# Finer patch transfers in a Gabor layer, and column tiles with a shift per phase in two convolution layers

## What was changed

The x tile and the first d tile are each loaded by four transfers, of the partitions y, y+4, y+8, ...; the second d tile still comes in one. In layers 1 and 2 each matmul on 128 x 128 weights becomes four on 128 x 32 columns, one for each phase of the output, each with its own shift of the window; so the tiles are eight of 8 rows x 64 columns, with no tile behind them, and one instruction of 128 x 512 evicts a tile. Layer 2's shifts fit four slots (K2). The loop over tiles on TensorE is written out. The statistics of layer 2's input are taken tile by tile during layer 1's evictions, each one tile late.

```diff
@@ -73,10 +73,9 @@
 
 
 K1 = 9
-K2 = 6
+K2 = 4
 TAPS = 9
-TILES = {1: [(i, 7) for i in range(0, 63, 7)] + [(63, 2)],
-         2: [(i, 8) for i in range(0, 64, 8)] + [(64, 1)]}
+TILES = 8
 PR1, PC1 = HR + 3, WR + 4
 MODES = 16
 TILES0 = 3
@@ -244,10 +243,6 @@
             else:
                 buf, at = HL1, kind * AREA1 * ROW
             return buf[:, at:at + (r1 - r0) * ROW].rearrange("p (r h w) -> p r h w", h=2, w=PADW)[:, :, h, 3:3 + n]
-
-        def bank(i):
-
-            return pc[:, i % 4, :] if i < 8 else py[:, i - 8, :]
 
         def cc(name):
             at, n = CONST_AT[name]
@@ -297,6 +292,7 @@
         group_stat = sem("group_stat")
         x_stat = sem("x_stat")
         x1_stat = sem("x1_stat")
+        x2_stat = sem("x2_stat")
         mag_hi = sem("mag_hi")
         filters_ready = sem("filters_ready")
         y_out = sem("y_out")
@@ -381,7 +377,7 @@
 
         JOBS = [(1, b) for b in range(B)] + [(2, b) for b in range(B)]
 
-        TILES_BEFORE = [sum(len(TILES[layer]) for layer, _ in JOBS[:k]) for k in range(2 * B + 1)]
+        TILES_BEFORE = [TILES * k for k in range(2 * B + 1)]
 
         def reflect(engine, rows, link):
 
@@ -458,14 +454,18 @@
 
                 t = q * CQ + cp
                 sp.wait_ge(conv_done, t * MARKS + (b * NQ * CQ * MARKS + X_IM))
-                src = bass.AP(planes_x, cp * (2 * XPL * PLANE) + q * QRUN + (b * C * XPL * PLANE + LEAD),
-                              [[PLANE, 2 * XPL], [ROW, 8], [1, LOAD]])
-                sp.dma_start(patch[:, buf, 2, 0:LOAD], src).then_inc(x_in[buf], 16)
+                for y in range(4):
+                    src = bass.AP(planes_x, cp * (2 * XPL * PLANE) + q * QRUN + (b * C * XPL * PLANE + LEAD + y * ROW),
+                                  [[PLANE, 2 * XPL], [4 * ROW, 2], [1, LOAD]])
+                    sp.dma_start(patch[y:P:4, buf, 2, 0:LOAD], src).then_inc(x_in[buf], 16)
                 sp.wait_ge(conv_done, t * MARKS + (b * NQ * CQ * MARKS + Y_IM))
-                for img in range(2):
-                    src = bass.AP(planes_d, cp * (2 * DPL * PLANE) + q * QRUN + ((b * C + img) * DPL * PLANE + LEAD),
-                                  [[PLANE, DPL], [ROW, 8], [1, LOAD]])
-                    sp.dma_start(patch[:, buf, img, 0:LOAD], src).then_inc(d_in[buf], 16)
+                for y in range(4):
+                    src = bass.AP(planes_d, cp * (2 * DPL * PLANE) + q * QRUN + (b * C * DPL * PLANE + LEAD + y * ROW),
+                                  [[PLANE, DPL], [4 * ROW, 2], [1, LOAD]])
+                    sp.dma_start(patch[y:P:4, buf, 0, 0:LOAD], src).then_inc(d_in[buf], 16)
+                src = bass.AP(planes_d, cp * (2 * DPL * PLANE) + q * QRUN + ((b * C + 1) * DPL * PLANE + LEAD),
+                              [[PLANE, DPL], [ROW, 8], [1, LOAD]])
+                sp.dma_start(patch[:, buf, 1, 0:LOAD], src).then_inc(d_in[buf], 16)
 
             def group_patches(b, q):
 
@@ -1138,14 +1138,15 @@
 
                 layer, b = JOBS[k]
                 if layer == 2:
-                    ve.wait_ge(tile_out, FREE + TILES_BEFORE[b + 1])
+                    ve.wait_ge(x2_stat, NCH * (b + 1))
+                    link(nc.vector.bn_aggr(mv[:, 0, :], out_stats(b).rearrange("p n s -> p (n s)")))
                 else:
                     if b == 1:
                         ve.wait_ge(x1_part, 2 * NCH)
                     else:
                         ve.wait_ge(x1_done, b - 1)
-                batch_stats(b)
-                aggregate(mv, 1)
+                    batch_stats(b)
+                    aggregate(mv, 1)
                 moments_of(mv, 1)
 
             def normalise(k):
@@ -1193,36 +1194,29 @@
 
                 layer, b = JOBS[k]
                 scale = lscale[:, 0:1] if layer == 1 else kscale[:, b:b + 1]
-                xb = X[:, b * NPIX:(b + 1) * NPIX].rearrange("p (r w) -> p r w", w=WR)
                 for i in range(i0, i1):
-                    w0, n = TILES[layer][i]
                     ve.wait_ge(tile_done, TILES_BEFORE[k] + i + 1)
-                    parts = [(32 * g, 32, g // 2, g % 2) for g in range(4)] if layer == 1 else \
-                        [(64 * a, 64, a, 0) for a in range(2)]
-                    cols = WR + 1 if layer == 1 else WR
-                    acc = bank(i)[:, 0:n * cols].rearrange("p (r w) -> p r w", w=cols)
-                    todo = []
-                    for at, size, a, e in parts:
-                        lo, hi = max(w0 - a, 0), min(w0 + n - a, HR)
-                        if lo < hi:
-                            todo.append((slice(at, at + size), lo, hi, lo + a - w0, e))
-                    for ps, lo, hi, r, e in todo:
-                        last = nc.vector.scalar_tensor_tensor(xb[ps, lo:hi, :], acc[ps, r:r + hi - lo, e:e + WR],
-                                                              scale[ps], xb[ps, lo:hi, :], ALU.mult, ALU.add)
-                    last.then_inc(tile_out, 1)
-                    if layer == 2 and i >= 2:
-
-                        x3_stats(k, i - 2)
-
-            def x3_stats(k, i):
-
-                at = JOBS[k][1] * NPIX + i * CHUNK
-                ve.wait_ge(tile_out, FREE + TILES_BEFORE[k] + i + 2)
-                return nc.vector.bn_stats(bst[:, i, :], X[:, at:at + CHUNK])
+                    xb = X[:, b * NPIX + i * CHUNK:b * NPIX + (i + 1) * CHUNK]
+                    nc.vector.scalar_tensor_tensor(xb, pc[:, i % 4, :], scale, xb, ALU.mult, ALU.add).then_inc(tile_out, 1)
+                    if i > 0:
+                        tile_stats(k, i - 1)
+
+            def out_stats(b):
+
+                return bstx[:, b * NCH:(b + 1) * NCH, :] if b < B - 1 else bst[:, NCH:2 * NCH, :]
+
+            def tile_stats(k, i):
+
+                layer, b = JOBS[k]
+                at = b * NPIX + i * CHUNK
+                ve.wait_ge(tile_out, FREE + TILES_BEFORE[k] + i + 1)
+                ins = nc.vector.bn_stats(out_stats(b)[:, i, :] if layer == 1 else bst[:, i, :], X[:, at:at + CHUNK])
+                if layer == 1:
+                    ins.then_inc(x2_stat, 1)
+                return ins
 
 
             for k in range(2 * B):
-                tiles = len(TILES[JOBS[k][0]])
                 if k == 0:
                     evict(0, 0, 2)
                     finish_norm(INJOB, 1, norm_ready, first=B - 1)
@@ -1231,7 +1225,8 @@
                     normalise(1)
                     x1(2)
                     x1(3)
-                    evict(0, 4, tiles)
+                    evict(0, 4, TILES)
+                    tile_stats(0, NCH - 1)
                     continue
                 following = k + 1 < 2 * B
                 adaptive = following and JOBS[k + 1][0] == 2
@@ -1246,9 +1241,10 @@
                 evict(k, 4, 5)
                 if adaptive:
                     filters(JOBS[k + 1][1])
-                evict(k, 5, tiles)
+                evict(k, 5, TILES)
+                last = tile_stats(k, NCH - 1)
                 if JOBS[k][0] == 2:
-                    link(x3_stats(k, NCH - 1))
+                    link(last)
                     link(nc.vector.bn_aggr(mv3[:, JOBS[k][1], :], bst[:, 0:NCH, :].rearrange("p n s -> p (n s)")))
 
 
@@ -1459,14 +1455,14 @@
 
                 t = i * 2 + at
                 pair, buf = at // 2 + 1, at % 2
-                pe.wait_ge(x_in[buf], i * 16 + 16 * pair)
+                pe.wait_ge(x_in[buf], i * 64 + 64 * pair)
                 pe.wait_ge(c_read, t + 1)
                 nc.tensor.sem_inc(passed, 1)
                 even_pass(buf, 0)
                 pe.wait_ge(square_done, t * TILES0 + 1)
                 nc.tensor.sem_inc(passed, 1)
                 even_pass(buf, 1)
-                pe.wait_ge(d_in[buf], i * 32 + 32 * pair)
+                pe.wait_ge(d_in[buf], i * 80 + 80 * pair)
                 pe.wait_ge(seeded, t * 2 + 1)
                 nc.tensor.sem_inc(passed, 1)
                 difference_pass(buf, 0)
@@ -1503,21 +1499,18 @@
             pe.wait_ge(lw_split, 2)
             nc.tensor.sem_inc(group_sums, 3)
 
-            def window_sum(k, to, row, rows, done=True):
+            def window_sum(k, to, row):
 
                 layer, b = JOBS[k]
-                nx, cols = (3, WR + 1) if layer == 1 else (3, WR)
-                total, mm = 3 * (K1 if layer == 1 else K2), 0
-                for s in range(total // 3):
-                    sy, sx = s // nx, s % nx
-                    if layer == 1:
-                        hi, lo = lwh[:, s, :], lwl[:, s, :]
-                    else:
-                        hi, lo = W2h[:, b % 2, s, :], W2l[:, b % 2, s, :]
+                nx, slots = (3, K1) if layer == 1 else (2, K2)
+                hi, lo = (lwh, lwl) if layer == 1 else (W2h[:, b % 2, :, :], W2l[:, b % 2, :, :])
+                for s in range(slots):
                     for wt, h in ((hi, 0), (hi, 1), (lo, 0)):
-                        last = nc.tensor.matmul(to, wt, PH[:, k % 2, h, bass.ds(row + sy, rows), sx:sx + cols],
```

(35 more changed lines are left out.)

## The computation

```python
x = x + _L0_conv_ref(_gn(x), L0_conv_filters, L0_conv_w1, L0_conv_b1)
x = x + _L1_conv_ref(_gn(x), L1_conv_weight)
x = x + _L2_conv_ref(_gn(x), L2_conv_w1, L2_conv_b1, L2_conv_w2, L2_conv_b2)
x = x + _L3_conv_ref(_gn(x), L3_conv_weights1)
```

```python
# layer 0: 24 complex Gabor filters of 15 x 15 on every channel, magnitudes mixed to 32 channels, normalised
feat = jax.lax.conv_general_dilated(xr, kern, window_strides=(1, 1), padding=[(pad, pad), (pad, pad)], ...)
mag = jnp.sqrt(feat[:, :, :, 0] ** 2 + feat[:, :, :, 1] ** 2)
y = jnp.einsum('oc,bchw->bohw', w1, mag) + b1[None, :, None, None]
...
# layer 1: a dense 5 x 5 convolution, 32 channels to 32, reflected borders
xp = jnp.pad(x, ((0, 0), (0, 0), (p, p), (p, p)), mode='reflect')
...
# layer 2: a 3 x 3 convolution of each channel, its taps made from the image's mean, borders of zeros
pooled = x.mean(axis=(2, 3))
hdn = jax.nn.relu(pooled @ w1 + b1)
kernels = (hdn @ w2 + b2).reshape(b, NK, K, K)
out = lax.conv_general_dilated(xg, wgt, window_strides=(1, 1), padding=[(pad, pad), (pad, pad)],
                               feature_group_count=b * NK, ...)
...
# layer 3: products of the 16 x 16 lowest modes of a Hartley transform
```

## The kernel as it stood

| | before |
|---|---|
| median of 3 runs | 2670.75 us (2670.35 to 2671.34) |
| the profiled execution's own time | 2670.51 us |
| its span | 2668.5 us |
| TensorE (PE) busy | 2516.6 us, 94% |
| VectorE (DVE) busy | 1954.7 us, 73% |
| ScalarE (ACT) busy | 1606.4 us, 60% |
| GpSimd (POOL) busy | 282.5 us, 11% |
| DMA bytes, mean rate | 536.30 MB, 201 GB/s |

### Profiler output for the unedited kernel

The page is one execution under the profiler, slowest core; times in us unless marked ns, Lnnn a source line. Parts: engine busy times, 40 slices in busy tenths (PEclk is TensorE's granted clock), DMA queues, the critical chain, the costliest instruction groups (busy, mean ns, idle before and its releaser), DMA issues.

```text
span 2668.5 us, 166607 instructions
## 1 busy us (share of the span) xinstructions
PE 2516.6 (94%) x73588; PEld 1553.1 (58%) x73588; DVE 1954.7 (73%) x3524; ACT 1606.4 (60%) x2900; POOL 282.5 (11%) x198
## 2 busy tenths in 40 slices
PE   4998899999999999999999999999999799997959
PEld 2554566566666676666666665665566355443524
DVE  6766688777777776777777666768876776887874
ACT  3776677777777777777777777777776311121300
POOL 0100021110100000100000000003300213121020
PEclk9999999999999999999999999999999899998979
DMA  6999999999999999999999999998888200001204
GB/s 207 258 249 257 240 278 298 301 246 221 261 258 261 263 255 234 221 244 262 258 265 261 246 233 236 232 220 201 212 214 223 84 5 1 1 0 52 85 22 173
DMA packets 143982, 536.30 MB, mean 201 GB/s; under 512 B 16256, under 2 KB 17084, under 8 KB 142528
## 3 DMA queue, kind: packets, MB, share of 16 engines
q1 hardware_dynamic: 143712, 535.67, 76.1%
q0 software_dynamic: 224, 0.06, 0.0%
HBM read 467.88 MB, written 67.78 MB: 201 GB/s over the span
## 4 chain that ended last, share of the span: by engine, by line
PE 81%; DVE 8%; DMA 7%; issue 2%; ACT 1%; POOL 1%; SPq 0%; DVEq 0%; ACTq 0%
PE pc L1423 23%; PE pc L1408 16%; PE py L1452 8%; PE pc L1518 8%; PE pn L1439 7%; PE pw L1439 5%; DMA patch<-planes_d 4%; PE pn L1410 3%; PE pw L1410 3%; PE pc L1601 3%; PE pc L1636 2%; DMA X<-xt 2%; DVE X L1210 1%; DVE bst L883 1%; DVE mhl L1011 1%
## 5 line engine op out<-in xcount | busy, mean ns | idle before, releaser
L1423 PE MATMUL pc<-patch,fwx 64*32 64x512 f16 x24576 | 856.6, 381 | 31.2 <-ACT pc L776 15.7
L1003 DVE TENSOR_TENSOR sqr<-sqr,sqi 128x512 f32<-128x512 f32 x768 | 486.4, 688 | 464.0 <-ACT sqi L785 434.9
L1408 PE MATMUL pc<-patch,fwx 64*32 64x512 f16 x12288 | 726.0, 378 | 4.9 <-DMA patch<-planes_x 4.9
L1011 DVE TENSOR_TENSOR mhl<-mag,mhl 128x512 f16<-128x512 f32 x768 | 622.5, 811 | 26.2
L1423 PEld LDWEIGHTS pc<-patch,fwx 64*32 64x32 f16 x24576 | 448.4, 92 | 275.7 <-issue 55.9
L1408 PEld LDWEIGHTS pc<-patch,fwx 64*32 64x32 f16 x12288 | 401.2, 92 | 224.4 <-issue 54.9
L793 ACT ACTIVATE mag<-sqr 128x512 f32<-128x512 f32 x768 | 458.2, 631 | 27.2 <-DVE sqr L1003 27.1
L1439 PE MATMUL pw<-patch,fwx 64*32 64x512 f16 x6144 | 437.9, 383 | 4.2 <-issue 4.2
L1439 PE MATMUL pn<-patch,fwx 64*32 64x512 f16 x6144 | 438.6, 383 | 2.9 <-issue 2.9
L1410 PE MATMUL pn<-patch,fwx 64*32 64x512 f16 x6144 | 389.8, 380 | 0.3 <-issue 0.3
L1410 PE MATMUL pw<-patch,fwx 64*32 64x512 f16 x6144 | 385.8, 377 | 0.0
(11 more groups left out here) (202 smaller groups left out, 2621.7 us busy)
## 6 DMA issues: line engine op xcount, KB each, us to landing
patch<-planes_d SPq DMA_DIRECT2D x512, 545.0 KB, 6.7
patch<-planes_x SPq DMA_DIRECT2D x256, 545.0 KB, 7.4
planes_d<-HL SPq DMA_DIRECT2D x12, 714.0 KB, 8.6
HL<-basis SPq DMA_DIRECT2D x32, 256.0 KB, 2.6
out<-X SPq DMA_DIRECT2D x32, 256.0 KB, 2.1
X<-xt SPq DMA_DIRECT2D x24, 256.0 KB, 11.9
wload<-ibasis SPq DMA_DIRECT2D x6, 1024.0 KB, 8.0
planes_d<-HL SPq DMA_DIRECT2D x16, 374.0 KB, 8.0
```

The costliest lines, as they stand in the source:

```text
L1003: nc.vector.tensor_tensor(sqr[:, p, :], sqr[:, p, :], sqi[:, p, :], ALU.add).then_inc(power_done, 1)
L1011: ins = nc.vector.tensor_tensor(mhl[:, par, 1, ORDER[i], :], mag[:, ORDER[i], :], mhl[:, par, 0, ORDER[i], :], ALU.subtract)
L1408: nc.tensor.matmul(quadrant(re_bank[ri], half, img), fwx[rows, buf, wt, 4 + 2 * kt + ri, :], moving, start=first, stop=kt == wt == 1)
L1423: last = nc.tensor.matmul(quadrant(bank, half, img), fwx[64 * t:64 * t + 64, buf, wt, 2 * kt + ri, :], window(buf, img, t, half, h, 4 * kt ...
```

## A guess before measuring

TensorE was taken to bound the convolution loop, patch transfers close behind, then layers 1 and 2, with gaps while the next image is prepared. Sum: 2671 - 12 (layer 1) - 45 (layer 2) + 3 = 2617 us, range 2588 to 2645.

## Timing with the edit

Faster: a run takes 2.5% less time than it did.

The changed kernel takes 2603.67 us (median of 4 runs, 2600.34 to 2607.08) beside 2670.55 us before: a ratio of 0.9754, 95% interval 0.9736 to 0.9772, so some 66 us less. The profiled execution took 2602.82 us and its span is 2601.0 us.

A forecast was written before the change was run, and what follows sets the result against it.

The forecast's parts named there:

- layer 2 (45): Layer 2: four slots for six make 96 groups, 21 us; three images save 12 us each, the last about 9.
- layer 1 (12): Layer 1: an image's matmuls go from 50 us to 47 if four column tiles run side by side; 12 us saved.
- a deduction of 3: Layers 1 and 2: 3 us added to the forecast time for less regular column tiles.
- the transfers: Convolution loop: same bytes in nine patch transfers instead of three; at best 13 us of waits and some contention; nothing counted.
- the period of an image: Layer 2: time from one image to the next, 39.0 us before, forecast near 27 us with the filters.
- the next image's preparation: Layer 2: statistics, two ScalarE passes of 3.8 us, GpSimd's subtraction of 7.6, beginning about 11 us in, then filters.
- The rival: Convolution loop: more completions stretch each of 256 channel pairs from 7.8 to 8.1 us, costing 77 us; chance of slower 0.06.

## Looking back

### Why the prediction was right, and where its sum was wrong

**The outcome.** The forecast was 2617 us, 54 us less than before, by layer 2 (45), layer 1 (12) and a deduction of 3. The kernel took 2603.7 us. The range was met and the sum came near by luck: the transfers were missing with 25.8 us, and layer 2 was too large by 6 and layer 1 by nearly 7. Had the transfers gained nothing, as forecast, the kernel would have stood near the 2628.9 us that it took with the tiles loaded whole again, also inside the range of 2588 to 2645. The measured 67.5 us of the span are 38.9 in layer 2, 25.8 in the convolution loop, 2.4 in layer 1, and 0.4 around them.

**Layer 2, forecast 45, measured 38.9: right mechanism, size 6 us too large.** The main cause of the measured outcome is that layer 2's shifts fit four slots of weights: they take 96 groups of matmuls an image where six took 144 single ones, eight tiles in 21.3 us instead of 31.4. With two slots of zeros added back the layer took 31 us more and the kernel 2632.7 us. The step that was off is the period of an image, forecast to fall from 39.0 us to near 27, which the next image's preparation would set; it fell to 28.2 and 29.5. The three images with a next one to prepare took 85.9 us (2256.0 to 2341.9) where it was 113.9 (2284.9 to 2398.8): 28.0 saved and not 36. The last saved 10.9 and not 9. TensorE did wait for preparation, but for the filters and not for the low part, whose subtraction on GpSimd ended 4.4 to 4.7 us before them in all three: 10.5 us in three waits. The filters were late because a VectorE product of 128 x 9 elements, 0.23 us when alone, took 6.0 us and ended 0.18 us after GpSimd's subtraction of 128 x 4096. With the subtraction in eight pieces the same product took 0.54 us, and the next six instructions 1.02 us each. In both kernels the instruction of this chain that stood still ended about when the GpSimd instruction under way did (a piece took 1.05 us), so the filters' chain stayed near its length (10.6 us, before 11.2), TensorE's waits for them fell only to 5.2 us, and the kernel took 2608.5 us, no less. Why it stands still is not shown. Not every VectorE instruction does: four small ones just ahead of the product ran beside the subtraction at 0.15 to 0.17 us each.

**Layer 1, forecast 12 less 3, measured 2.4: one price was off.** Each phase at its own shift does make tiles of 512 columns and spares the tenth tile. But the 27 short matmuls of that tile cost 1.54/27 = 0.057 us each (54 matmuls of the two last tiles took 6.83 us, 27 of the full ones 5.29) and not 0.1, which is 4.6 us less to save over four images. The deduction was right in kind and size: a group of four column tiles costs 47.75/216 = 0.221 us where one matmul of 128 columns and 512 pixels costs 31.45/144 = 0.218, 2.3 us in all. So the four column tiles do run side by side, and cost 1% more than the one matmul they replace. The period of an image goes from 49.2 to 48.1 us. The two periods between the second and the fourth image bring 2.2 us; the stretch ahead of them was 0.5 us longer than before and the one behind them 0.7 us shorter, which makes 2.4.

**The transfers, forecast nothing, measured 25.8: the step that failed.** The prediction read TensorE's waits, found 13.2 us for the d patches, took that "and some contention" as the most that could be had, and counted nothing. The waits were the wrong view: they name what ended a wait, and most of what a slow queue cost stood under other names. From 60 to 310 us VectorE waited 28.9 us for image loads (17.6 after). TensorE was busy 80.4 of the 100 us from 200 on, at a granted clock of 0.97 and then 0.90, and after the change 90.6 us, at 1.00 and then 0.93. The chain of waits before, in the stretch where images are loaded, and the same after (start us, length us, what):

```profile
192.56 15.14 DMA X<-xt
...
232.86 10.35 DMA X<-xt
...
270.50 16.60 DMA X<-xt
```

```profile
194.38 7.61 DMA X<-xt
...
258.51 11.99 DMA X<-xt
```

These loads were not changed; their median to landing went from 11.9 to 6.5 us, and it was 11.5 with the patch tiles loaded whole again, so it is the patch transfers on the same queue that held them up. From 200 to 300 us TensorE did 454 more matmuls, at 0.028 us each (100 us for 3624) 12.5 us, about half the gain. With both tiles loaded whole again, and the rest of the change kept, the loop ended at 2057 us again and the kernel took 2628.9 us.

**What about the transfers did it.** Not the source: reading neighbouring rows instead of rows four apart left the kernel at 2606.2 us. And not the smaller size alone: with as many transfers of the same size and the same source, but each to 32 neighbouring partitions, the kernel took 2718.8 us and the loop 105 us more. What differs between this kernel and the changed one is the partitions that each transfer writes: with those four apart a packet takes 176 ns in the mean, with neighbouring ones 213. Why the partitions matter is not shown, nor why a whole tile, which has all of them, is slower too (267 ns for a packet of 512 B and more, where it is 238 with the partitions four apart): no trace shows which partitions an engine writes, no run changed the order inside a whole tile, and what the smaller size adds to the stride is open.

**The rival, 2694 us by more completions on a full queue, did not come.** There were 24,576 more packets under 512 B, and the DMA share from 900 to 1100 us fell from 0.96 to 0.83. The danger was real in another form: with small transfers to neighbouring partitions the same number of packets made it 2718.8 us.

### What to carry to other kernels

When a DMA queue is nearly full, as here at 0.96 of a stretch, price a change of its transfers by packet time and by every load on that queue, and look at the chain of waits in the stretches where other loads run; the waits that name the changed tensor are not a bound (13.2 us here, and 25.8 came). In a strided load ask two things of its pattern: how many planes, or other outermost steps, one transfer reads (with four the DMA digit was 2 and the kernel took 4124.7 us, with 16 the share was 0.99 and it took 2718.8), and how far apart the partitions of one transfer lie (176 ns a packet with those four apart, 213 with neighbouring ones). Cutting a layer's matmuls pays in full only down to the time that the next image's preparation takes (an image still came every 28.2 and 29.5 us here, with 21.3 us of matmuls), and a small VectorE instruction beside a long GpSimd one can cost what is left of the GpSimd one (6.0 us here in place of 0.23).

### What the runs showed of the hardware that was not expected

- Loads of 32 partitions from four planes of eight rows moved 105 GB/s with two tenths of the DMA engines' time busy, and left four packets under 512 B each; loads of the same 32 partitions from 16 planes of two rows left 16 each. The kernels took 4124.7 and 2718.8 us.
- The stride of the partitions written changed the mean packet by a fifth (176 against 213 ns), packets under 512 B included.
- In the kernel with the loads from four planes each TensorE's mean granted clock was 0.875 instead of 0.983, and it waited for d patches 253 times in 256 bodies.
- Splitting a long GpSimd instruction into eight freed VectorE only in part: it let in one of the filters' instructions a piece, so their chain took 10.6 us against 11.2.
